# A four-layer graph network on one core: layer norms in two parts, elu in two VectorE operations, sums for a maximum on GpSimd, and a store in groups

### Which function is being tuned?

```python
x = layernorm(x + segment_sum((x @ W0)[dst] * w_e, src) + b0)
x = layernorm(x + relu(x @ Ws.T + bs + mean_of_neighbours(x) @ Wn.T + bn))
h = relu(mean_of_neighbours(x) @ Wl + x @ Wr + bl)
x = layernorm(x + relu(h @ Wm1 + bm1) @ Wm2 + bm2)
h = x @ W3 + b3                        # attention layer
e = leaky_relu((h @ a[:F])[src] + (h @ a[F:])[dst], 0.2)
e = exp(e - max(e))                    # max over all edges
hp = segment_sum(e * h[dst], src) / (segment_sum(e, src) + 1e-8) + x
x = layernorm(x + elu(layernorm(hp) * gamma + beta))
```

### What was edited?

1. Layers 0 to 2: the map of group q and the turn to rows of group q-2 alternate on TensorE, and VectorE's addition of x alternates with the statistics. The layer norm runs in two parts, groups 0 to 3 and 4 to 6; the moments are put together from the halves that `bn_stats` writes, in six small operations for each part instead of 25 `bn_aggr`. The dense sums of the first columns also go in two parts.
2. Maximum: GpSimd does the masking and adding for the first two sweeps' columns while later sweeps run, with `arow` scaled once; VectorE reduces these sums and handles the last sweep's columns.
3. Elu: ScalarE reads PSUM itself (gamma and beta as scale and bias), VectorE needs two operations for a group instead of three, and x is added by a matmul with the identity. The table of Exp is loaded ahead.
4. The store goes in four groups of blocks, each as 112 and 13 partitions; so does the first load of `dst`.

```diff
+        X3_DVE, X3_ACT = (0, 2, 4), (1, 3, 5, 6)
+        SPREAD = ((0, 112), (112, P))
+        LAG = 2
+        NA = 4
+        PARTS = (range(NA), range(NA, NQ))
...
@@ sync
-            sp.dma_start(dst_i[:], dst.rearrange("(p c) -> p c", p=P)).then_inc(dst_loaded, 16)
+            for p0, p1 in SPREAD:
+                sp.dma_start(dst_i[p0:p1, :], dst.rearrange("(p c) -> p c", p=P)[p0:p1, :]).then_inc(dst_loaded, 16)
...
+            for q0, q1 in ((0, 2), (2, 4), (4, 6), (6, NQ)):
+                for q in range(q0, q1):
+                    sp.wait_ge(*emptied("back4", q))
+                h = slice(q0 * QB, min(H, q1 * QB))
+                for p0, p1 in SPREAD:
+                    sp.dma_start(out.rearrange("(h p) d -> p h d", p=P)[p0:p1, h, :], x[p0:p1, h, :]).then_inc(out_stored, 16)
+                    stores += 16
             sp.wait_ge(x_new, 4)
-            sp.dma_start(out.rearrange("(h p) d -> p h d", p=P), x[:]).then_inc(out_stored, 16)
-            sp.wait_ge(out_stored, 16)
+            sp.wait_ge(out_stored, stores)
@@ gpsimd
+                nc.gpsimd.tensor_scalar(arow, arow, small[:, 25:26], small[:, 27:28], ALU.mult, ALU.add).then_inc(early_max, 1)
+                for w in range(NS - 1):
...
+                    nc.gpsimd.tensor_scalar(reach[:, c], smax[:, c], 0.5, None, ALU.is_ge).then_inc(early_max, 1)
+                    pool.wait_ge(early_max, 3 * w + 2)
+                    nc.gpsimd.tensor_tensor(reach[:, c], reach[:, c], arow[:, c], ALU.mult).then_inc(early_max, 1)
+                    pool.wait_ge(early_max, 3 * w + 3)
+                    nc.gpsimd.tensor_tensor(reach[:, c], reach[:, c], smax[:, c], ALU.add).then_inc(early_max, 1)
@@ tensor
+            def linear_turned(name, terms, frm, added=None):
...
+                for q in range(NQ + LAG):
+                    if q < NQ:
+                        linear(name, terms, [q])
+                    if q >= LAG:
+                        fill(TURNED[name], turn, [q - LAG])
+            def features_and_sums(name, flag, layer):
+                to_features(name, x, PARTS[0])
+                pe.wait_ge(*emptied(name, 1))
+                with pe.If(flag > 0):
+                    dense_sums(layer, 0, 0, NA * QB)
+                to_features(name, x, PARTS[1])
+                with pe.If(flag > 0):
+                    dense_sums(layer, 0, NA * QB, H)
+                    for q in range(1, NQ):
+                        dense_sums(layer, q, 0, H)
...
-            to_nodes("back4", yT)
+            for q in range(NQ):
+                pe.wait_ge(*emptied("fwd3n", q))
+                for j, b in enumerate(BLOCKS[q]):
+                    to = acc[0:P, q, j * D:(j + 1) * D]
+                    nc.tensor.matmul(to, ident[0:P, 0:P], x[:, b, :], start=True, stop=False)
+                    last = nc.tensor.matmul(to, yT[:, b * P:(b + 1) * P], ident[:], start=False, stop=True)
+                last.then_inc(mm_done, 1)
@@ scalar
+                if k == 1:
+                    nc.scalar.activation(pidx[:, 1:2], eps[:], ACT.Exp)
...
-                act.wait_ge(elu_in, q + 1)
-                nc.scalar.activation(aggT[:, c], yT[:, c], ACT.Relu, scale=-1.0).then_inc(elu_min, 1)
+                act.wait_ge(mm_done, filled("fwd3n", q))
+                nc.scalar.activation(aggT[:, c], acc[:, q, 0:cw], ACT.Relu, scale=NG3, bias=NBE3).then_inc(elu_min, 1)
                 act.wait_ge(elu_min, q + 1)
-                nc.scalar.activation(aggT[:, c], aggT[:, c], ACT.Exp, scale=-1.0).then_inc(elu_exp, 1)
+                nc.scalar.activation(xT[:, c], aggT[:, c], ACT.Exp, scale=-1.0).then_inc(elu_exp, 1)
@@ vector
+            def moments(n, k, last=None):
...
+                nc.vector.tensor_tensor(shift[:, c], stats[:, c, 1], stats[:, c, 4], ALU.subtract)
+                link(nc.vector.tensor_tensor(mv[:, c, 1], stats[:, c, 2], stats[:, c, 5], ALU.add))
...
+            def layer_norm(name, n, to, ahead, between=None, end=None):
+                for q in range(NQ):
+                    ahead(q)
+                    if q >= LAG:
+                        last = group_stats(name, q - LAG)
+                    if q - LAG == NA - 1:
+                        moments(n, 0, last)
+                scales(n, 0)
+                normalised(name, 0, to)
+                if between:
+                    between()
+                for q in range(NQ - LAG, NQ):
+                    last = group_stats(name, q)
+                moments(n, 1, last)
+                scales(n, 1)
+                normalised(name, 1, to)
...
+                for w, (first, pieces) in enumerate(SWEEPS):
+                    if w > 1:
+                        reached(w - 2)
...
-                link(nc.vector.tensor_scalar(urow, smax, 0.5, -BIG, ALU.is_lt, ALU.mult))
-                link(nc.vector.scalar_tensor_tensor(out=smax, in0=smax, scalar=s(15), in1=urow, op0=ALU.mult, op1=ALU.add))
-                link(nc.vector.tensor_tensor_reduce(urow, smax, arow, 1.0, -2.0 * BIG, ALU.add, ALU.max, s(2)))
+                last_sweep = slice(DONE, N)
+                link(reached(NS - 2))
+                link(nc.vector.scalar_tensor_tensor(out=urow[:, last_sweep], in0=smax[:, last_sweep], scalar=0.5, in1=arow[:, last_sweep],
+                                                    op0=ALU.is_ge, op1=ALU.mult))
+                link(nc.vector.tensor_tensor_reduce(urow[:, last_sweep], smax[:, last_sweep], urow[:, last_sweep], 1.0, -BIG,
+                                                    ALU.add, ALU.max, s(2)))
...
+            moments(4, 0, row_stats(0))
+            link(row_stats(1))
+            scales(4, 0)
+            moments(4, 1)
+            for q in X3_DVE:
+                if q == NA:
+                    scales(4, 1)
+                row_scaled(q)
+            def elu(q):
+                if q < NQ:
+                    c0, cw = GROUPS[q]
+                    dve.wait_ge(elu_min, q + 1)
+                    nc.vector.scalar_tensor_tensor(out=yT[:, c0:c0 + cw], in0=acc[:, q, 0:cw], scalar=G3[:], in1=aggT[:, c0:c0 + cw],
+                                                   op0=ALU.mult, op1=ALU.add).then_inc(elu_in, 1)
+                if q >= 1:
...
+                    nc.vector.scalar_tensor_tensor(out=yT[:, c0:c0 + cw], in0=xT[:, c0:c0 + cw], scalar=BE3M, in1=yT[:, c0:c0 + cw],
+                                                   op0=ALU.add, op1=ALU.add).then_inc(ev_dve, 1)
```

More of the change, by code:

```diff
@@ L112, in gnn_stack @@
         cols = sb("cols", [128, 5, 16])
+        NG3, NBE3, BE3M = (cols[:, k, 13:14] for k in range(3))
         prev_i = sb("prev_i", [P, 1], I32)
@@ L203, in gnn_stack @@
         smax = yT[:, 0:N]
+        DONE = SWEEPS[-1][0] * P
+        reach = hidden[:, 0, 0:DONE]
         sd = small[0:P, 32:32 + H]
@@ L277, in gnn_stack @@
         max_in = sem("max_in")
+        early_max = sem("early_max")
         max_out = sem("max_out")
@@ L330, in gnn_stack @@
         NUMBER = {name: n for n, (name, _) in enumerate(ROUNDS)}
+        LAG = 2
+        NA = 4
+        TURNED = {"lin0": "back0", "lin1": "back1", "l2o": "back2"}
+        FOLLOWED = {"back0": "fwd1", "back1": "fwd2", "back2": "fwd3"}
+        FILLED, EMPTIED = [], {id(ev_dve): [], id(ev_act): []}
+        for name, by in ROUNDS:
+            if name in TURNED:
+                for q in range(NQ + LAG):
+                    FILLED += [(name, q)] * (q < NQ) + [(TURNED[name], q - LAG)] * (q >= LAG)
+            elif name not in TURNED.values():
+                FILLED += [(name, q) for q in range(NQ)]
+            EMPTIED[id(ev_dve)] += [(name, q) for q in range(NQ) if by[q] is ev_dve]
+            if name in FOLLOWED:
+                after = FOLLOWED[name]
+                for half in (range(NA), range(NA, NQ)):
+                    for n in (name, after):
+                        EMPTIED[id(ev_act)] += [(n, q) for q in half if ROUNDS[NUMBER[n]][1][q] is ev_act]
+            elif name not in FOLLOWED.values():
+                EMPTIED[id(ev_act)] += [(name, q) for q in range(NQ) if by[q] is ev_act]
         def filled(name, q):
-            return NQ * NUMBER[name] + q + 1
+            return FILLED.index((name, q)) + 1
         def emptied(name, q):
-            n = NUMBER[name]
-            s = ROUNDS[n][1][q]
-            return s, sum(1 for _, by in ROUNDS[:n] for t in by if t is s) + sum(1 for t in ROUNDS[n][1][:q + 1] if t is s)
+            s = ROUNDS[NUMBER[name]][1][q]
+            return s, EMPTIED[id(s)].index((name, q)) + 1
         def all_emptied(eng, name):
@@ L345, in all_emptied, with shares, blocks_in @@
             eng.wait_ge(*emptied(name, NQ - 2))
-        def shares(name, s):
-            return [(q, *GROUPS[q]) for q in range(NQ) if ROUNDS[NUMBER[name]][1][q] is s]
+        def shares(name, s, part=range(25)):
+            return [(q, *GROUPS[q]) for q in range(NQ) if ROUNDS[NUMBER[name]][1][q] is s and q in part]
+        PARTS = (range(NA), range(NA, NQ))
+        def blocks_in(part):
```

(179 more changed lines are left out.)

59 lines of the change are left out of this document (27 added, 32 removed).

### Where does the old version spend its time?

How to read it: one execution, slowest core, us unless ns; L and a number is a source line. 1 busy time by engine, 2 the same in 40 slices (tenths; PEclk the granted TensorE clock), 3 DMA queues, 4 the chain that set the end, 5 groups by cost and what they waited for, 6 DMA issues and landing times.

```text
span 991.8 us, 18685 instructions
## 1 busy us (share of the span) xinstructions
PE 836.5 (84%) x7375; PEld 603.3 (61%) x7375; DVE 681.4 (69%) x1219; ACT 434.6 (44%) x832; POOL 15.2 (2%) x19
## 2 busy tenths in 40 slices
PE   4478889999999999979987999979899999999050
PEld 0366667777777776444444444448799788788030
DVE  4999989888888885470036002272899799799992
ACT  5365667777777776230013001121644444443151
POOL 2300000000000000000000000000000000000000
PEclk9579999999999999989998999986999999999655
DMA  3210111111310000404330520000111211211002
GB/s 115 83 47 18 48 31 48 52 54 36 90 61 34 35 35 18 150 1 139 143 134 10 187 85 25 0 1 1 31 53 42 54 48 33 59 48 26 2 0 65
DMA packets 34769, 53.11 MB, mean 54 GB/s; under 512 B 6015, under 2 KB 23199, under 8 KB 34566
## 3 DMA queue, kind: packets, MB, share of 16 engines
q1 hardware_dynamic: 33734, 49.51, 15.5%
q0 software_dynamic: 832, 2.56, 0.9%
q10 hardware_dynamic: 128, 0.00, 0.0%
HBM read 40.20 MB, written 11.85 MB: 52 GB/s over the span
## 4 chain that ended last, share of the span: by engine, by line
issue 45%; PE 35%; DVE 15%; ACT 2%; DMA 1%; DVEq 0%; ACTq 0%; POOL 0%; POOLq 0%
PE acc L713 13%; PE acc L643 7%; PE acc L728 6%; PE acc L700 5%; PE acc L729 3%; DVE arena L1256 2%; DVE arena L1262 2%; DVE arena L1263 2%; DVE arena L1254 1%; DVE stats L1084 1%; PE acc L626 1%; DVE aggT L1273 1%; DVE x L1497 1%; DMA dst_i<-in_dst 1%; DVE mv L1071 1%
## 5 line engine op out<-in xcount | busy, mean ns | idle before, releaser
L838 PE MATMUL acc<-arena 128*125 (+2 forms) x1250 | 162.4, 280 | 12.6 <-DVE arena L1469 10.2
L728 PE MATMUL acc<-arena 128*128 128x100 f16 x1568 | 149.7, 213 | 24.6 <-DVE arena L1263 24.6
L838 PEld LDWEIGHTS acc<-arena 128*125 128x125 f32 (+1 forms) x1250 | 145.0, 187 | 26.3 <-issue 18.7
L728 PEld LDWEIGHTS acc<-arena 128*128 128x128 f16 x1568 | 131.4, 102 | 43.3 <-DVE arena L1263 29.6
L713 PE MATMUL acc<-arena 128*128 128x500 f32 (+3 forms) x350 | 153.0, 559 | 0.2 <-ACT arena L944 0.2
L729 PE MATMUL acc<-arena 128*128 128x50 f16 x1568 | 145.3, 192 | 0.0
L1016 ACT ACTIVATE arena<-aggT,col 128x1000 f32<-128x1000 f32 (+3 forms) x75 | 93.9, 1257 | 97.6 <-DVE arena L1469 97.6
L729 PEld LDWEIGHTS acc<-arena 128*128 128x128 f16 x1568 | 127.4, 99 | 15.3 <-issue 14.1
L643 PE MATMUL acc<-arena 125*128 125x512 fp8e4 (+1 forms) x700 | 132.3, 352 | 0.0
L1469 DVE SCALAR_TENSOR_TENSOR arena<-arena,col,acc 128x750 f32<-128x750 f32 (+3 forms) x100 | 102.4, 1024 | 23.7 <-ACT arena L1016 21.1
L1256 DVE TENSOR_TENSOR arena<-arena 128x4096 f16<-128x4096 f16 x49 | 112.0, 2285 | 0.0
(11 more groups left out here) (223 smaller groups left out, 914.0 us busy)
## 6 DMA issues: line engine op xcount, KB each, us to landing
arena<-counts SPq DMA_DIRECT2D x12, 1600.0 KB, 6.8
counts<-arena SPq DMA_DIRECT2D x25, 400.0 KB, 2.5
arena<-counts SPq DMA_DIRECT2D x50, 128.0 KB, 2.1
arena<-counts SPq DMA_DIRECT2D x25, 144.0 KB, 2.2
x<-in_x SPq DMA_DIRECT2D x5, 312.5 KB
normT<-inverse_degrees SPq DMA_DIRECT2D x1, 1562.5 KB, 6.4
out_x<-x SPq DMA_DIRECT2D x1, 1562.5 KB
arena<-counts SPq DMA_DIRECT2D x2, 400.0 KB, 3.0
```

Of the source, the lines that this page charges most:

```text
L728: nc.tensor.matmul(to, lo[:, pr, :, c], key[:, pr, 0:2 * KW, c], start=True, stop=False)
L838: last = nc.tensor.matmul(acc[0:P, a, o * (D + 1):(o + 1) * (D + 1)], e3[ph % 2][0:m, c:c + P], hN[0:m, bass.ds(b, 1), 0:D + 1].rearrange( ...
```

### How fast was the old version?

| what | value |
|---|---|
| median of 3 runs (lowest to highest) | 995.95 us (994.1 to 996.09) |
| the profiled execution, its time and span | 993.64 us, 991.8 us |
| PE / VectorE / ScalarE / GpSimd busy | 836.5 / 681.4 / 434.6 / 15.2 us |
| mean granted clock of TensorE | 0.925 |
| last sweep's VectorE work ends | 916.5 us after the span's start |
| store of the result issued | 974.33 us |

### What did the forecast say?

The prediction saw a chain of TensorE, VectorE and ScalarE waiting at each layer norm, with almost no overlap after the last sweep. Terms summed to about minus 26 us, less 1 for disturbance: 971 us, range 962 to 981.

### What happened to the run time?

Faster: a run takes 2.4% less time than it did.

The changed kernel takes 972.03 us (median of four runs, 970.17 to 973.84) against 995.7 us: ratio 0.9759, 95% interval [0.9743, 0.9775]. The predicted 971 us, range 962 to 981, held.

What follows compares the result with a forecast made beforehand.

Steps and rivals of the forecast that it cites:

- the store: Final store of the result: starting before the last blocks are normalised and using more DMA engines, minus 12 us.
- layer 0: First layer's map, turn and norm, alternating and in two parts: minus 2.5 us.
- layer 1: Second layer: alternating and normalising in two parts starts the dense sums earlier, with one interruption: minus 4.5 us.
- Layer 2: Third layer in the same two-part form: about minus 0.5 us, since its PE time only moves.
- The maximum: Around the sweeps: only the last sweep's 1000 columns stay on VectorE; minus 3 us, after 1 for added scalars.
- scalars: Scalar operations added ahead of the sweeps: a charge of 1 us.
- GpSimd's disturbance of VectorE: GpSimd's passes disturb VectorE: 1 us taken off the summed gain.
- The tail: Behind the sweeps: fewer elu operations on VectorE, statistics partly overlapped, but two fp32 matmuls per block: minus 2.5 us.
- the prediction's way to a slower time: GpSimd holds up VectorE in the sweeps and doubled matmuls at lower clock bound the end: 1000 us; slower 0.03.
- The head: Start of the kernel: first load of the edges in 112 and 13 partitions gives about 1 us.

### Why was the prediction right, and which terms were not?

**The main cause is the store, and it is the number of partitions in a piece.** The prediction gave the store 12 us because one piece of 125 partitions kept three tenths of the DMA engines busy at 109 GB/s for 15 us behind the last block. The time from the last block to the end fell from 17.7 to 6.0 us. With the store changed alone, the old kernel took 983.06 instead of 995.77 us, and 6.4 us passed behind its last block. Within the new kernel, groups of 125 partitions in one piece kept 109 GB/s and cost 6.3 us (978.37 us); pieces of 62 and 63 partitions, as many requests as with 112 and 13, fell to 43 GB/s for long stretches and cost 17.6 us (989.6 us); 112 and 13 partitions in one store behind the last block cost 3.3 us (975.37 us). From the last block to the end, 125 partitions in four groups left 13.5 us, 112 and 13 partitions in one store 8.7 us, both together 6.0 us. So the spread over engines is most of it and the early start the rest. The rates fit five engines of about 21.8 GB/s for 125 partitions (109/5) and two for 62 (43/2 is 21.5).

The Trainium skill, page "DMA: Bandwidth & Descriptors", section "Why a DMA increments its semaphore by 16 and not by 1", states the rule: a transfer runs on the largest number of engines, up to 16, that divides the outermost size of both its sides. By that rule the traces agree: 125 gives 5 (three tenths of 16), 62 gives 2 (43 GB/s), 112 gives 16 (nine tenths busy).

**Layer norms of layers 0 and 1: right in kind, layer 0 sized too small and layer 1 too large.** The prediction gave layer 0 2.5 us and layer 1 4.5 us, because the dense sums could start on the first part. From its map to layer 1's map, layer 0 became 3.2 us shorter (3.2 to 3.9 us in the five profiled executions with this code: the changed kernel and its variants). Layer 1, from its map to layer 2's first addition, became 4.3 us shorter in the changed kernel's profiled execution, but 1.8 to 4.3 us in the five. These are readings of the traces; no run undid this part, so the shares of the alternation and of the two parts are open.

**Layer 2: wrong in sign.** The prediction had it half a microsecond faster, "since its PE time only moves". It became slower: 46.56 us before, 49.50 us after, from its first addition to the first maximum. With layer 2 put back in the old form, the rest unchanged, the stretch took 46.99 us and the kernel 969.82 us. So 2.5 of the 2.9 us are the new form's. The next map starts only when both parts have been turned back, so nothing uses the first part early, while the second part comes late. VectorE's wait in the second part of layer 2's norm, from the timeline:

```profile
654.21 0.22 DVE L1165 RECIPROCAL rstd<-rstd 125x9 f32<-125x9 f32 x1 [1.23 <-ACT rstd L979]
```

ScalarE takes the second square root only behind the first part's copies, and VectorE waits 1.23 us for it. The wait and the added operations hardly moved the map: it starts 23.18 us after the first addition, 22.90 us before the change and 23.30 us with the old form put back. But TensorE is idle between its two sets of turns, and the step that the prediction left out is the clock of what comes next. The stretches of this part of the changed kernel (PE, PEld, DVE, ACT, POOL busy us, granted clock, DMA share, GB/s):

```profile
649.80:653.30 3.50, 3.50 (x16) 3.17 (x16) 3.04 (x15) 2.03 (x6) 0.00 (x0) 0.53 0.02 5
653.30:656.10 2.80, 0.01 (x1) 0.01 (x1) 1.82 (x7) 2.21 (x6) 0.00 (x0) 1.00 0.00 0
656.10:657.70 1.60, 1.60 (x10) 1.60 (x11) 1.57 (x5) 0.07 (x1) 0.00 (x0) 0.63 0.00 0
657.70:664.20 6.50, 6.50 (x18) 3.07 (x17) 3.00 (x6) 2.10 (x4) 0.00 (x0) 0.83 0.00 0
664.20:667.40 3.20, 3.20 (x30) 3.20 (x28) 0.63 (x5) 0.51 (x1) 0.00 (x0) 0.90 0.00 0
667.40:682.40 15.00, 15.00 (x73) 14.98 (x72) 1.17 (x10) 0.00 (x0) 0.00 (x0) 0.50 0.01 1
```

and the same of the kernel before:

```profile
661.20:665.50 4.30, 4.30 (x25) 4.30 (x26) 4.15 (x13) 3.89 (x11) 0.00 (x0) 0.60 0.01 4
665.50:671.00 5.50, 5.50 (x20) 2.75 (x18) 2.97 (x5) 2.11 (x4) 0.00 (x0) 1.00 0.00 0
671.00:675.00 4.00, 4.00 (x39) 4.00 (x38) 0.86 (x7) 0.50 (x1) 0.00 (x0) 0.99 0.00 0
675.00:688.00 13.00, 13.00 (x63) 12.98 (x63) 0.94 (x8) 0.00 (x0) 0.00 (x0) 0.50 0.00 1
```

Before, one unbroken run of turns, mostly at the 1.2 GHz level, was followed by the next map at 2.4 GHz (1.00). After, TensorE stands 2.8 us between the two sets of turns, the second set is granted 0.63, and the map behind it 0.83: its products take 6.54 us, not 5.42 us. TensorE is busy through the whole 6.50 us of that row, and 6.50 us at 0.83 make 5.4 us at 1.00 (an estimate), so the clock accounts for it. The narrow products behind the map take 18.4 us until the first maximum before and 19.9 us after: the row at 0.50, the 1.2 GHz level, covers 15.0 us instead of 13.0 us. With layer 2 in the old form they take 18.4 us again. So 2.7 of the 2.9 us lie in the map (1.1 us) and in the narrow products (1.5 us), both on a busy TensorE at a lower clock for longer, and 0.3 us ahead of them. The run prices the whole form; the clock's part is read from the rows, not isolated.

**The maximum: undersized.** The prediction allowed 3 us after a charge for scalars and another reduction between sweeps. From the sweeps' last operation to the division the time fell by 4.6 us, 12.50 to 7.91 us; the scalars cost 0.24 us behind the first maximum and at most 0.4 us ahead of it, and the reduction is hidden, since the sweeps take 211.31 us before and 211.32 us after. The microsecond allowed for GpSimd's disturbance of VectorE was not seen either; of GpSimd's 15.6 us during the sweeps only some 7 us fell beside a VectorE operation, the rest in VectorE's waits for ScalarE at the start of a sweep. One of GpSimd's passes, and VectorE's operations during it and after it (timelines of the two engines):

```profile
776.08 2.58 POOL L633 TENSOR_TENSOR hidden<-hidden,yT 128x1125 f32<-128x1125 f32 x1
```

```profile
776.28 1.26 DVE L1603 SCALAR_TENSOR_TENSOR yT<-acc,col,yT 128x1000 f32<-128x1000 f32 x1
...
778.84 1.25 DVE L1603 SCALAR_TENSOR_TENSOR yT<-acc,col,yT 128x1000 f32<-128x1000 f32 x1
...
786.66 1.25 DVE L1603 SCALAR_TENSOR_TENSOR yT<-acc,col,yT 128x1000 f32<-128x1000 f32 x1
```

The operation takes 1.26 us under the pass and 1.25 us without one.

The Trainium skill, page "SBUF — State Buffer", section "SBUF: two separate sides", says that VectorE and GpSimd exclude each other at one shared port pair when VectorE runs a 2-port mode, or reads two operands from SBUF beside a GpSimd operation that reads SBUF. VectorE's two operations of the sweeps read one of their two tensors from PSUM, and the trace agrees: 1.26 us under a pass, 1.25 us without.

**The tail: right.** 2.1 us less from the division to the last block, 2.5 us predicted. The fp32 matmuls that add x now bound it: their chain runs almost without a break from 942.5 to 955.0 us, and VectorE's last statistics wait for it. Over its first 4 us the granted clock is 0.59, then 0.99. A pair of products takes 0.63 us and then 0.38 us, in the timeline:

```profile
945.48 0.63 PE L955 MATMUL acc<-x,ident 125*125 125x128 f32 x2
946.33 0.54 PE L955 MATMUL acc<-x,ident 125*125 125x128 f32 x2
946.93 0.38 PE L955 MATMUL acc<-x,ident 125*125 125x128 f32 x2
```

So the prediction's way to a slower time, a tail bound by the doubled matmuls at the lower clock, was there for 4 us only.

**The head: gained and not kept.** The first load of the edges, now in 112 and 13 partitions, brought the edge search forward by 1.75 us (1 predicted), but layer 0's map began between 412.8 and 416.9 us in five executions with this head, and at 414.4 and 414.9 us in two without it. The gain is smaller than that spread.

The sum was right, 25 us against 23.7 us measured, because the store was sized well (12 us predicted, 11.7 us measured). The rest is in part luck: layer 2 came out 3.4 us worse than predicted, and the maximum, layer 0 and the absent disturbance by GpSimd together came out some 3 us better.

### What carries over to other kernels?

A store in pieces of 125 or 62 partitions kept few DMA engines busy here, also when it was cut into more requests: split it so that the bulk has a multiple of 16 partitions, as 112 and 13 here, and look at the busy share of the DMA engines in the stretch, not over the span. Cutting a layer norm in parts pays where something behind it can start on the first part (about 3 us in layers with dense sums); where all must be there anyway it cost 2.5 us (layer 2), by the rows through the break in TensorE's work and the lower clock behind it, and not through the added operations.

### What did the runs show beyond the prediction?

- Two pieces of nearly equal size were worse than one: 62 and 63 partitions took 21.7 us from the last block to the end, 125 in one piece 13.5 us.
- One engine moved about 21.8 GB/s in the narrow stores, but with all sixteen the store stayed at some 250 GB/s, 15.6 GB/s for each: 2.3 times the rate took three times the engines.
- GpSimd's passes over 1125 and 1000 columns, 15.6 us during the sweeps and some 7 us of them beside VectorE's operations, left these operations at 1.25 to 1.26 us.
